# Routed experts on sorted blocks of 128 rows instead of on every row, in a two-layer language model on one core

### What does this kernel compute?

```python
gate_probs = jax.nn.softmax(x @ gate_w.T, axis=-1)          # 16 experts
top_v, top_i = jax.lax.top_k(gate_probs, 4)
top_v = jax.nn.softmax(top_v, axis=-1)
combine = jnp.einsum('tk,tke->te', top_v, jax.nn.one_hot(top_i, 16))
for e in range(16):
    routed += combine[:, e:e+1] * (gelu(x @ re_w1[e] + re_b1[e]) @ re_w2[e] + re_b2[e])
for j in range(2):
    shared += gelu(x @ se_w1[j] + se_b1[j]) @ se_w2[j] + se_b2[j]
h = h + routed + shared / 2
```

### What does the change do?

The router sorts the rows of each group of 512 by expert. Each expert's rows are padded to whole blocks of 128; 31 blocks suffice for 2,048 rows and 16 experts. The rows are scattered into a DRAM buffer by position, loaded as blocks, turned on TensorE, run through the expert that owns the block, stored back, and gathered again, four for each row, one pass later. The owner of each block is read into a register, and the block's weights are loaded from DRAM for it. The shared experts stay as they were. Beside that the attention steps move by one (IN from 1 to 2 and so on), one selection schedule is shifted, the mix phase no longer loads all weights, the first attention clears the row buffer, and semaphores of the first two phases are freed. The core of the diff:

```diff
+TOPK = 4
+NB = (QT * P * TOPK) // P + 15
+SLOTS = NB * P
 ...
 # mix phase, TensorE: counts and ranks of the rows of each expert
+            for i in range(2):
+                nc.tensor.matmul(ps_l[i][:, :], ones[:, :], masks[:, i * W4:(i + 1) * W4], ...)
+            for i in range(2):
+                nc.tensor.matmul(ps_y[i][:, :], tri[:, :], masks[:, i * W4:(i + 1) * W4], ...)
 ...
 # mix phase, VectorE: some 45 operations, of them on all 128x1024 values
+            done(nc.vector.tensor_tensor(place[:, :, :], place[:, :, :], above[:, :, :], ALU.mult))
+            done(nc.vector.tensor_tensor_scan(flat(order), flat(restart), flat(above), 0.0, ALU.mult, ALU.add))
+            for q in range(TOPK):
+                done(nc.vector.scalar_tensor_tensor(out=pick[:, :, :], in0=order[:, :, :], scalar=float(q + 1), in1=place[:, :, :], ...))
+                done(nc.vector.tensor_reduce(place_k[:, :, q], pick[:, :, :], X, ALU.add))
 ...
+            for q in range(TOPK):
+                done(nc.vector.scalar_tensor_tensor(out=pick[:, :, :], in0=order[:, :, :], scalar=float(q + 1), in1=keep["comb"][:, :, :], ...))
+                done(nc.vector.tensor_reduce(keep["wk"][:, :, q], pick[:, :, :], X, ALU.add))
 ...
 # tower
-    S = E + SH
+    RS = (NB + 1) // 2
+    S = RS + SH
+    LD = NB + SH * FC
+    WB, XB = 3, 4
 ...
-        IN, QKV, TURN, SC, OUT, FIN, S1 = 1, 2, 4, 5, 11, 13, 14
+        IN, QKV, TURN, SC, OUT, FIN, S1 = 2, 3, 5, 6, 12, 14, 15
 ...
 # SyncE: weights of a block by the register of its owner, rows in, results out
+            def weights(k, s):
+                user = s - WB if s >= WB else max(i for i in range(RS) if i % WB == s) - (RS + 1)
+                for j, n in enumerate(blocks(s)):
+                    if not isinstance(k, int) or k or s >= WB:
+                        sp.wait_ge(sm["y_ready"], ONE + k * (RS + 1) + user + 1)
+                    e = sp.value_load(eb[0:1, ds(k * NB + n, 1)], min_val=0, max_val=E - 1)
+                    sp.dma_start(wr[:, s % WB, j, :], d["wr"][ds(e, 1), :, :].rearrange("a p n -> (a p) n")
+                                 ).then_inc(wr_in[s % WB][j], 16)
 ...
+            def results(k, s):
+                n = len(blocks(s))
+                sp.wait_ge(sm["y_copied"], ONE + k * RS + s + 1)
+                sp.dma_start(dst, ys[:, s % 2, 0:n, :]).then_inc(ys_stored[s % 2], 16)
 ...
 # GpSimd: 16 scatters two passes ahead, 16 gathers after the last store
+                        nc.gpsimd.indirect_dma_start(
+                            out=scr["xs"], out_offset=bass.IndirectOffsetOnAxis(ap=pos_s[:, n:n + 1], axis=0),
+                            in_=xr[:, t, :], in_offset=None).then_inc(scattered, 16)
 ...
+            def gather(k):
+                pool.wait_ge(sm["combined"], ONE + k * TOPK)
 ...
+                for p in range(2):
+                    wait_apart(pool, cst, ys_stored[p], k * (8 * RS) + 8 * RS)
+                for n in range(N):
+                    nc.gpsimd.indirect_dma_start(
+                        out=yg[:, n, :], out_offset=None, in_=scr["xs"],
+                        in_offset=bass.IndirectOffsetOnAxis(ap=pos_g[:, n:n + 1], axis=0),
+                    ).then_inc(gathered, 16)
 ...
+            def one_pass(j, more):
+                gather(j)
+                norms_first(j)
+                if more:
+                    scatter(j + 2)
+                norms_last(j)
 ...
 # TensorE
             def hidden(k, s):
+                if s < RS:
+                    pe.wait_ge(sm["xt_kept"], ONE + k * RS + max(s + 1, 2))
+                    for j, n in enumerate(blocks(s)):
+                        pe.wait_ge(wr_in[s % WB][j], ...)
+                        pe.wait_ge(sm["hid_done"], ONE + k * LD + max(n - 1, 0))
+                        for c in range(FC):
+                            last = mm(ps_h[n % 2][:, col(c)], wr[:, s % WB, j, col(c)], xs_t[:, s % 2, col(j)], ...)
+                        last.then_inc(sm["h_ready"], 1)
+                    return
 ...
 # ScalarE
+                    for j, n in enumerate(blocks(s)):
+                        act.wait_ge(sm["h_ready"], ONE + k * LD + n + 1)
+                        for c in range(FC):
+                            last = nc.scalar.activation(hid[:, s % 2, c, j * P:(j + 1) * P], ps_h[n % 2][:, c * P:(c + 1) * P],
+                                                        ACT.Gelu, bias=wr[:, s % WB, j, 2 * F + c:2 * F + c + 1])
+                        last.then_inc(sm["hid_done"], 1)
 ...
 # VectorE
-                for t in range(QT):
-                    last = stt(out=tile(k, t), in0=ps_y[s % 2][:, t * P:(t + 1) * P],
-                               scalar=comb[:, ds(k * QT + t, 1), s - SH], in1=tile(k, t), op0=ALU.mult, op1=ALU.add)
+            def combine(k):
+                v.wait_ge(sm["moe_done"], ONE + k + 1)
+                v.wait_ge(gathered, k * (16 * QT * TOPK) + 16 * QT * TOPK)
+                for q in range(TOPK):
+                    for t in range(QT):
+                        last = stt(out=tile(k, t), in0=yg[:, t * TOPK + q, :],
+                                   scalar=wk[:, ds(k * QT + t, 1), q], in1=tile(k, t), op0=ALU.mult, op1=ALU.add)
+                    last.then_inc(sm["combined"], 1)
+                    wait_apart(v, cst, sm["combined"], k * TOPK + q + 1)
 ...
+                    if a is not None and s == IN - 1:
+                        combine(a)
+                        attn_first(a)
```

More of the change, by code:

```diff
@@ L9 @@
 U32 = mybir.dt.uint32
+I32 = mybir.dt.int32
 X = mybir.AxisListType.X
@@ L64, in tokens_phase @@
         ids_copied = sem("ids_copied")
-        gathered = [ctx.enter_context(nc.semaphore(f"tok_gathered{i}")) for i in range(2)]
+        gathered = [nc.alloc_semaphore(name=f"tok_gathered{i}") for i in range(2)]
         feat_used = sem("feat_used")
@@ L234, in _ @@
                     nc.scalar.copy(xt[:, p], ps[p][:, :]).then_inc(xt_copied, 1)
+    return sems + gathered
 def attention0_phase(nc, d, cst, scr):
@@ L522, in _ @@
         def _(pool):
+            nc.gpsimd.memset(zeros[:, :], 0.0).then_inc(zeros_set, 1)
+            pool.wait_ge(zeros_set, ONE + 1)
+            for c in range(G):
+                pool.dma_start(scr["xs"][c * SLOTS:(c + 1) * SLOTS, :].rearrange("(p r) n -> p (r n)", p=P),
+                               zeros[:, :]).then_inc(rows_zeroed, 16)
             with pool.Fori(0, NP) as hp:
@@ L605, in _ @@
             one_pair(NP - 1, False)
+    return sems + [rows_zeroed]
 def mix_phase(nc, d, cst, scr, keep):
@@ L640, in mix_phase @@
         row2 = sb("row2", [P, SEQ])
+        tri = sb("tri", [P, P])
+        ones = sb("ones", [P, P])
+        steps = sb("steps", [P, NB])
+        bases = sb("bases", [P, G])
+        total = sb("total", [P, G, QT, E])
+        begin = sb("begin", [P, G, QT, E])
+        blocks = sb("blocks", [P, G, E])
+        more = sb("more", [P, G, E])
+        ends = sb("ends", [P, G, E])
+        place = sb("place", [P, SEQ, E])
+        order = sb("order", [P, SEQ, E])
+        pick = sb("pick", [P, SEQ, E])
+        place_k = sb("place_k", [P, SEQ, TOPK])
+        end_row = sb("end_row", [P, E])
+        passed = sb("passed", [P, E, NB])
+        owner = sb("owner", [P, NB])
+        owner_i = sb("owner_i", [P, NB], I32)
         comb_now = sb("comb_now", [P, 2, QT, E + 2])
@@ L922, in add_biases @@
                                         keep["h1"][:, t, :], ALU.add).then_inc(b_added, 1)
+            wide_e = [P, G, E]
+            for i in range(2):
+                v.wait_ge(total_ready, ONE + i + 1)
+                done(nc.vector.tensor_copy(flat4(total)[:, i * W4:(i + 1) * W4], ps_l[i][:, :]))
+            done(nc.vector.memset(begin[:, :, 0, :], 0.0))
+            for t in range(1, QT):
+                done(nc.vector.tensor_tensor(begin[:, :, t, :], begin[:, :, t - 1, :], total[:, :, t - 1, :], ALU.add))
@@ new lines, in _ @@
+            done(nc.vector.tensor_tensor(more[:, :, :], begin[:, :, QT - 1, :], total[:, :, QT - 1, :], ALU.add))
+            done(nc.vector.tensor_scalar(blocks[:, :, :], more[:, :, :], 0.0, None, ALU.is_gt))
+            for t in range(1, QT):
+                done(nc.vector.scalar_tensor_tensor(out=blocks[:, :, :], in0=more[:, :, :], scalar=float(t * P),
+                                                    in1=blocks[:, :, :], op0=ALU.is_gt, op1=ALU.add))
+            done(nc.vector.tensor_tensor_scan(flat(ends), flat(restart)[:, 0:G * E], flat(blocks), 0.0, ALU.mult, ALU.add))
@@ new lines, in _ @@
+            done(nc.vector.tensor_tensor(blocks[:, :, :], ends[:, :, :], blocks[:, :, :], ALU.subtract))
+            v.wait_ge(gate_in, ONE + 80)
+            done(nc.vector.scalar_tensor_tensor(out=blocks[:, :, :], in0=blocks[:, :, :], scalar=float(P),
+                                                in1=bases[:, :].unsqueeze(2).broadcast_to(wide_e), op0=ALU.mult, op1=ALU.add))
+            for t in range(QT):
```

(177 more changed lines are left out.)

166 lines of the change are left out of this document (120 added, 46 removed).

### Where does the old version spend its time?

The page is one execution under the profiler, slowest core; times in us unless marked ns, Lnnn a source line. Parts: engine busy times, 40 slices in busy tenths (PEclk is TensorE's granted clock), DMA queues, the critical chain, the costliest instruction groups (busy, mean ns, idle before and its releaser), DMA issues.

```text
span 4375.1 us, 80292 instructions
## 1 busy us (share of the span) xinstructions
PE 3848.0 (88%) x23296; PEld 2812.6 (64%) x23296; DVE 3353.2 (77%) x10101; ACT 2115.7 (48%) x4774; POOL 331.6 (8%) x559
## 2 busy tenths in 40 slices
PE   1699999659999999999999999999999999999753
PEld 0587888656667676766666676766666676766531
DVE  5677767341118888888888889898888889898999
ACT  2547546113455464645455464646455464646311
POOL 7211111110000000000000000000000000000000
PEclk9999999768999999999999999999999999999755
DMA  2232333640000000000000000000000000000000
GB/s 89 82 102 97 127 108 100 214 144 19 3 1 4 7 1 7 1 7 1 7 1 7 7 1 7 1 7 1 7 3 4 7 1 7 1 7 1 3 3 3
DMA packets 66760, 131.07 MB, mean 30 GB/s; under 512 B 7882, under 2 KB 18397, under 8 KB 64173
## 3 DMA queue, kind: packets, MB, share of 16 engines
q1 hardware_dynamic: 60381, 108.35, 7.5%
q0 software_dynamic: 3664, 13.67, 0.9%
q10 hardware_dynamic: 2304, 4.20, 0.2%
HBM read 92.63 MB, written 33.55 MB: 29 GB/s over the span
## 4 chain that ended last, share of the span: by engine, by line
PE 57%; DVE 7%; issue 6%; ACT 6%; DVEq 0%; ACTq 0%; POOL 0%; DMA 0%; SPq 0%; POOLq 0%
PE tow_ps_h L1117 23%; PE tow_ps_y L1126 17%; DVE tow_best L1608 3%; DVE tow_work L1614 3%; PE tow_ps_x L1164 3%; PE tow_ps_x L1184 3%; PE tow_ps_x L1233 2%; PE tow_ps_x L1173 1%; PE tow_ps_x L1257 1%; PE tow_ps_x L1224 1%; PE tow_ps_x L1216 1%; ACT tow_qk_n L1411 1%; ACT tow_p_s L1367 1%; PE tow_ps_x L1146 1%; PE tow_ps_x L1265 1%
## 5 line engine op out<-in xcount | busy, mean ns | idle before, releaser
L1359 ACT ACTIVATE tow_hid<-tow_ps_h,b 128x512 f32<-128x512 f32 x1152 | 787.7, 687 | 911.6 <-PE tow_ps_h L1117 898.2
L1117 PE MATMUL tow_ps_h<-tow_xm,w 128*128 128x512 f32 x2304 | 1152.4, 633 | 80.4 <-issue 37.9
L1126 PEld LDWEIGHTS tow_ps_y<-w,tow_hid 128*128 128x128 f32 x9216 | 1070.5, 192 | 64.2 <-issue 60.3
L1126 PE MATMUL tow_ps_y<-w,tow_hid 128*128 128x128 f32 x9216 | 1095.4, 275 | 0.0
L1614 DVE MATCH_REPLACE8 tow_work<-tow_best,tow_work 128x256 f32<-128x256 f32 (+1 forms) x1856 | 983.8, 537 | 0.0
L1608 DVE MAX8 tow_best<-tow_work 128x8 f32<-128x256 f32 (+1 forms) x1856 | 928.9, 542 | 0.7
L1117 PEld LDWEIGHTS tow_ps_h<-tow_xm,w 128*128 128x128 f32 x2304 | 391.5, 196 | 673.1 <-ACT tow_hid L1359 428.4
L1524 DVE SCALAR_TENSOR_TENSOR h<-tow_ps_y,comb,h 128x128 f32 (+1 forms) x1024 | 288.4, 343 | 268.6 <-PE tow_ps_y L1126 268.6
L1452 ACT COPY tow_ch_t<-tow_ps_x 128x512 f32<-128x512 f32 (+1 forms) x192 | 98.2, 512 | 280.4 <-PE tow_ps_x L1224 277.4
L477 ACT ACTIVATE att_p_s<-att_s_s,att_ntop 128x128 f32<-128x128 f32 x512 | 199.0, 390 | 20.1 <-DVE att_ntop L557 17.3
L1224 PE MATMUL tow_ps_x<-ident,tow_chosen 128*128 128x128 f32 x640 | 112.6, 294 | 90.1 <-DVE tow_chosen L1630 61.0
(11 more groups left out here) (196 smaller groups left out, 4874.2 us busy)
## 6 DMA issues: line engine op xcount, KB each, us to landing
att_rel_v<-in_pv SPq DMA_DIRECT2D x128, 256.0 KB, 2.9
att_xg<-scr_xt SPq DMA_DIRECT2D x64, 256.0 KB, 2.6
scr_o<-att_o_t SPq DMA_DIRECT2D x16, 1024.0 KB, 4.9
mix_og<-scr_o SPq DMA_DIRECT2D x16, 1024.0 KB, 6.1
w<-in_w POOLq DMA_DIRECT2D x18, 256.0 KB, 4.1
w<-in_w POOLq DMA_DIRECT2D x1, 4608.0 KB, 13.9
scr_h<-tok_h_out SPq DMA_DIRECT2D x16, 256.0 KB, 2.7
scr_xt<-tok_xt SPq DMA_DIRECT2D x16, 256.0 KB, 2.3
```

The source lines that it names most:

```text
L1117: mm(ps_h[n % 2][:, :], w1[:, s, col(c)], xm[:, :], start=True, stop=True).then_inc(sm["h_ready"], 1)
L1126: last = mm(ps_y[s % 2][:, col(t)], hid[:, s % 2, c, col(t)], w2[:, s, c, :], start=(c == 0), stop=(c == FC - 1))
L1359: nc.scalar.activation(hid[:, s % 2, c, :], ps_h[n % 2][:, :], ACT.Gelu, bias=b1[:, s, c:c + 1]).then_inc(sm["hid_done"], 1)
```

### How long did it take before?

| | us |
|---|---|
| median of 3 runs (lowest to highest) | 4372.15 (4369.44 to 4377.97) |
| span of the profiled execution | 4375.1 |
| TensorE busy in it | 3848.0 (88%) |
| VectorE busy | 3353.2 (77%) |
| ScalarE busy | 2115.7 (48%) |
| GpSimd busy | 331.6 (8%) |
| TensorE's share of the chain that ended last | 57% |
| four 128x128 transposes on TensorE | 0.60 |
| one ScalarE EXP of 128x128 (second attention) | 0.373 |
| issue of one indirect row gather on GpSimd (tokens phase), median | 0.944 |
| such a gather to landing, median | 2.6 |

### What was predicted before the run?

In the tower VectorE was to replace TensorE as the bound, at 169 us a pass: 4372 - 406 (14 passes) - 50 (first two passes) + 45 (sorting) = 3961 us; predicted 3960 us, 8 times in 10 within 3810 to 4130.

### Did it help?

The edit cost 15.9% of the run time.

| | before | after |
|---|---|---|
| median, us | 4373.09 (4369.44 to 4377.97, 4 runs) | 5071.41 (5051.3 to 5074.87, 4 runs) |
| ratio to before, 95% interval | | 1.1589 (1.1572 to 1.1605) |
| span of the profiled execution | 4375.1 | 5072.6 |
| start to the first second-layer attention | 1157.2 | 1260.3 |
| from there to the last one, 15 passes | 2919.8 | 3517.4 |

The last three rows are stretches of the profiled executions, read from GpSimd's first norm instruction of each pass. Of the 697.5 us between the two profiles, 597.6 lie in the passes, 103.1 before them, and the tail gives 3.2 back.

What follows compares the result with a forecast made beforehand.

Steps and rivals of the forecast that it cites:

- VectorE becomes the bound with about 158 us of work a pass: Tower pass: VectorE falls from 171 us, losing 64 weighted adds (18 us) and regaining 16 (about 5 us), and outlasts TensorE.
- VectorE's gaps come to 11 us, which makes a pass of 169 us: Tower pass: combining waits some 40 us for store and gathers, against similar selection work; 169 us a pass, 406 us saved.
- the return chain of stores and gathers, 40 to 45 us: Tower: if it lies bare on VectorE every pass, 203 us a pass and about 4490 us in all; slower 0.08.
- the weights, 16 MB a pass, fit: Tower: each pass's 16 MB of weight loads take less than half the pass at the page's best rate.
- TensorE falls to 132 us a pass: Tower: from 189 us, 135 us of experts give way to 78 us for two shared experts, 31 blocks and their transposes.
- the first part loses 45 us to sorting and the first passes win 50: Router: sorting adds about 45 us on VectorE, on the path; the first two passes, without selection, save about 50 us.

### Why the forecast of 3960 us was wrong

The main cause: a load that waits in SyncE's program holds every load and store behind it. The new tower loads the router rows of a later group at step 3, behind a wait for scatters that GpSimd issues only after the second attention's norms. SyncE stood there 57 us a pass (857 us over 15), the block weights of the following steps were issued late, TensorE stood 440 us for them in all and VectorE 616 us for attention scores, which TensorE's program has behind those blocks (51 us in the kernel before). With nothing but that load moved to step 14 the kernel took 4644 us instead of 5071. The output store had the same fault in small: at the end of SyncE's pass VectorE waited 136 us for it in all, and with it moved to step 5 as well the kernel took 4503 us. These two placements are 569 of the 698 us that the kernel had become slower.

- **That VectorE becomes the bound with about 158 us of work a pass.** The sum of its work was right: 157 us were measured. But nothing bounded a pass by work; it took 244 us, with VectorE idle for 87.
- **That VectorE's gaps come to 11 us, which makes a pass of 169 us.** This is the step that failed: the gaps were 87 us. The forecast added up what each engine does and looked for waits in one chain only, the return of the results. The order of SyncE's program, 31 weight loads a pass among loads and stores that wait for four engines, was in the full diff (the core of it shown above leaves the router-row load out) and was not followed. With both placements mended, 42 us of gaps a pass were left, and with the combination (VectorE's adding of the gathered rows) placed a step's selections earlier as well 35 us (4387 us, ratio to the kernel before 1.0034).
- **That the return chain of stores and gathers, 40 to 45 us, is the way to slower, at about 4490 us.** The kernel did become slower, but by another way. From the last block's store to the issue of the last gather a pass took 26 us, and the combination began another 26 us later. VectorE waited for gathers 27 us in the whole run, in two waits, and with the combination 8.6 us earlier in each pass 37 us, in three: the gathers were back in time, and the kernel became 116 us faster by the earlier place.
- **That the weights, 16 MB a pass, fit.** Right: loading a sixteenth of them with both placements mended gave 4503 us again. With the placements as changed it saved 58 us of 5071, in one run.
- **That TensorE falls to 132 us a pass.** It was busy for 152 us. The work was priced at the clock of the kernel before; in the new passes, in which it often stood, TensorE was granted 0.78 of its clock where it had been 0.98, a mean between its levels of 1.2 and 2.4 GHz. Sixteen records of the block product took 1.95 us after steady work, which is about what the forecast had priced, and 3.62 us after a stand of 20 us. TensorE's work was no bound even so, with 92 us to spare in a pass; how much of the others' waiting for it comes from the lower clock was not tried.
- **That the first part loses 45 us to sorting and the first passes win 50.** Sorting took 37 us on VectorE, in which no other engine worked. The forecast left out that the row buffer's clearing, 32 MB by DMA at the start of the first attention, holds that attention's own inputs: some 50 us, shown by spreading the clearing (4453 us instead of 4503). In all the second attention began 103 us later instead of earlier; the other parts of that (scatters and loads before the first block can start, and the first gathers) were read from the trace and not tried one by one.

Left open: with both placements mended and the combination earlier, a pass still takes 191 us for 156 us of VectorE work. VectorE then waits for TensorE's scores and head products (217 and 149 us in the whole run; 51 and 176 us in the kernel before, so only the first has grown), which stand in TensorE's fixed order between blocks. That this order, and not the lower clock, is the reason is not shown; taking it apart wasn't tried. Nor was a kernel with all mends at once, nor one that issues the scatters earlier on GpSimd instead of moving the load on SyncE.

The Trainium skill's page "Perfetto Trace Analysis", section "DMA Instruction — HWDGE (DVE, Sync)", draws the semaphore wait on the issuing sequencer, ahead of the making of descriptors. The trace agrees: in one pass SyncE issued nothing for 65 us, and the weight loads came 1.3 us after the waiting load had been let go, and not while it waited.

### What carries over to other kernels?

When work moves from memory that is resident to memory that is loaded on the way, the program of the engine that issues the loads can become part of the critical path, as it did here: write down, for each wait in it, when that wait ends in the pass and what stands behind it, as one would for a compute engine. A load with a far deadline and a late wait belongs behind the loads with near deadlines. A sum of busy times says what a pass could be; here the view of the waits of the DMA-issuing queue said why it wasn't.

### What did the runs show of the hardware?

A 512 KB load on SyncE's queue took 29.9 us to land beside 32 MB of clearing issued at the same time from GpSimd's queue. It took 4.2 us where the clearing went out in 64 parts over the phase, the first of them 19 us behind the load, and 4.3 us in the kernel before, which clears nothing. The Trainium skill's page "DMA: Bandwidth & Descriptors", section "Queues, rings and completion order", says that each DMA engine goes round the queues packet by packet; the trace agrees in so far as the load landed at about 175 us, while the DMA engines stayed fully busy until about 225 us; it took seven times as long as without the clearing. Loading 16 MB or 1 MB of weights a pass made no measurable difference once the loads were issued early (4503 us both). One indirect transfer of 128 rows took GpSimd 0.96 us, 1.26 us from start to start, for scatters and 0.94 and 1.25 us for gathers, and the durations were the same in the kernel of 4387 us, where VectorE was busy 72% of the time instead of 63%.
